# An expert tile's inner layer as one task, its gate product on VectorE, narrower causal masks

## Chip, cores and metric

The kernel runs on one core of a Trainium2 chip. The metric is device time in microseconds, the median of three runs of the whole program.

## The reference, cut to what matters

The program computes two gated layers over 2048 tokens of width 128. The first (a state-space scan and a quantised feed-forward) is not touched. The second takes the normalised tokens `xn` and computes

```
q, k, v = heads(xn @ w_attn + b_attn)          # 16 heads of 8
p = softmax(where(causal, q k^T * scale, -inf)) # per head, 2048 x 2048
s = (p v) @ w_proj + b_proj
e = argmax(softmax(xn @ Wg + bg))               # one of 8 experts per token
h = silu(xn @ W1[e] + b1[e])                    # 512 wide
g = silu((h @ W2[e] + b2[e]) * top weight)
x = x + s * g
```

The change concerns the `-inf` above the diagonal and the line with `h`.

## The kernel before

**Attention.** The 2048 rows form four groups (g = 0 to 3) of 512; the 16 heads form four quads. A unit is a group and a quad, 16 units in all (`UNITS`), those of group 3 the longest. A unit goes through two passes. In the first, TensorE makes score products of 128 rows by up to 512 keys (`max_pair`, L1627) and VectorE reduces each to its row maxima (`take_max`, L1115 and L1112); the maxima of a unit (L1122) are split into three bf16 parts on GpSimd (L755 to L758), turned by TensorE, copied by ScalarE (L1377), stored and loaded as extra rows of the query tile. In the second pass the transposed scores come with the maximum already subtracted (`key_pair`, L1651), ScalarE takes their exponentials (L1420), and TensorE multiplies them with the values (`values`, L1668). One block of 128 keys of a unit is a set: for a full set four heads, four exponentials of 512 columns.

**Masks.** For diagonal blocks the mask is added by TensorE ahead of the scores: a product of `pick` (which selects 64 rows) with `mask64` (0 or -1e30) for c = 0 and 1, each for two row halves b that run side by side, so four products of 128 columns, or of 2 x 128 where two heads share a bank (L1622 for maxima, L1646 for keys).

**Experts.** Tokens are sorted by expert into NS = 23 tiles of 128. Per tile j: its tokens are loaded and turned (L1739, L1396), the inner layer is made in two tasks of four matrix instructions each (`hidden` 2j and 2j + 1, L1746), each into the first half of a PSUM bank; `expert_bias` on VectorE (L1154) adds b1 to each half into `zb`; ScalarE takes tanh(z/2) (L1401) and then adds 1 in an Identity pass (L1403); GpSimd multiplies by z (L746), which gives 2 silu(z); TensorE makes the outer layer (`output`, L1751), VectorE halves and adds b2 (L1165), and SyncE stores the tile. GpSimd's queue also issues the four gathers of each tile's weights (L739). `th` and `zb` exist once, `hid` and the weights twice.

**Order.** `plan` makes the order of all tasks on every engine in Python ahead of the program: it keeps each task's dependencies, a price in us for each, the seven PSUM banks of a ring with their readers, and picks the next task by its earliest start and a rank (`HURRY`, with the backlog of the reading engine). Every engine executes its list strictly in this order, with semaphore waits. TensorE's score products use two row halves, values use column groups, all others the full array. The last units' maxima are taken at about 563 us; after that only keys, values and the last expert tiles are left, then each token collects its expert's result (L772, L777), and the gated result is combined and stored.

Of the kernel before, what the change touches and what calls it, by code (L numbers as in the profile page):

```python
# [19 lines left out]
ALU = mybir.AluOpType  # L20
# [65 lines left out]
def plan(units, sets, first):  # L86
# [11 lines left out]
    for j in range(NS):  # L98
        moe += [("transpose", j), ("hidden", 2 * j), ("hidden", 2 * j + 1), ("output", j)]
    prep = [("logits", 0), ("rank", 0)] + [(k, g) for g in range(2, G) for k in ("k", "q", "v")]  # L100
# [5 lines left out]
        "dve": [[("normalise", u) for u in range(nu)], [("bias", g) for g in GROUPS],  # L106
                [("expert_out", j) for j in range(NS)], [("expert_bias", j) for j in range(2 * NS)],
                [(f"parts_{k}", g) for g in range(2, G) for k in "kq"], [("value_bias", g) for g in range(2, G)],
# [9 lines left out]
               [("load_slots", j) for j in range(NS)], [("store_out", j) for j in range(NS)]],  # L118
        "pool": [[("parts_of_max", u) for u in range(nu)], [("expert_hidden", j) for j in range(NS)],
                 [("scatter", t) for t in range(T)] + [("weights", n) for n in range(4 * NS)], [("gather", 0)]],  # L120
# [11 lines left out]
    def needs(task):  # L132
# [17 lines left out]
        if kind == "take":  # L150
# [18 lines left out]
            "experts": lambda: ([], 1.6, 0.1),  # L169
            "expert_bias": lambda: ([("hidden", n)] + ([("expert_hidden", n // 2 - 1)] if n >= 2 else []), 0.43, 0.1),  # L170
            "expert_hidden": lambda: ([("tanh", n)] + ([("output", n - 2)] if n >= 2 else []), 1.3, 0.1),
            "expert_out": lambda: ([("output", n)] + ([("store_out", n - 2)] if n >= 2 else []), 0.3, 0.1),
# [5 lines left out]
            "load_slots": lambda: ([("transpose", n - 2) if n >= 2 else ("scatter", T - 1)], 0.6, 2.2),  # L178
            "copy_slots": lambda: ([("transpose", n)] + ([("hidden", 2 * n - 3)] if n >= 2 else []), 0.3, 0.1),
            "tanh": lambda: ([("expert_bias", 2 * n + 1)], 1.3, 0.1),  # L180
            "store_out": lambda: ([("expert_out", n)], 0.6, 2.5),
# [10 lines left out]
            "transpose": lambda: ([("load_slots", n), ("pv", LATER["expert", 0] + LATER["expert", 1] * n // 2)], 0.3, 0.2),  # L192
            "hidden": lambda: ([("copy_slots", n // 2), ("weights", 4 * (n // 2) + 3)], 0.6, 0.2),
            "output": lambda: ([("expert_hidden", n)], 1.1, 0.2),
# [12 lines left out]
    def scores(task, start):  # L207

        kind, n = task
        if kind == "max":  # L210
            u, i, c, jj = max_list[n]
            w, nh, own = GN if c < units[u][0] else MAX_W[i], 1 if jj is not None else 2, c == units[u][0]
            used = [0, 1]
        else:
            s, heads = key_list[2 * n]
            w, nh, own, used = cols(s), len(heads), diagonal[s], [0, 1]
        now, until = start, list(halves)
        for width in ([nh * P] * 2 if own else []) + [w] * nh:
# [73 lines left out]
def build(nc, a, out):  # L292
    ctx = ExitStack()
    with ctx:
# [129 lines left out]
        ssm_pe = sem("ssm_pe"); ssm_dve = sem("ssm_dve")  # L424
        mean_ready = sem("mean_ready"); sq_ready = sem("sq_ready"); scale_ready = sem("scale_ready"); xn_ready = sem("xn_ready"); table_ready = sem("table_ready"); dn_ready = sem("dn_ready"); unit_ready = sem("unit_ready"); dskip_ready = sem("dskip_ready"); tanh_ready = sem("tanh_ready"); th_ready = sem("th_ready")
        xn2_tr = sem("xn2_tr"); xt2_ready = sem("xt2_ready")
# [171 lines left out]
        def _(pool):  # L598
# [141 lines left out]

            def expert_hidden(j):

                pool.wait_ge(th_ready, j + 1)
                if j >= 2:
                    pool.wait_ge(y_done, j - 1)
                pool.tensor_tensor(hid[:, j % 2, :], th[:, :], zb[:, :], ALU.mult).then_inc(hid_ready, 1)  # L746

            def parts_of_max(u):
# [11 lines left out]
            for kind, n in order["pool"]:  # L760
                if kind == "scatter":
                    scatter(n)
                elif kind == "parts_of_max":
                    parts_of_max(n)
                elif kind == "weights":
                    expert_weights(n)
                elif kind == "expert_hidden":
                    expert_hidden(n)
            for b in range(2):
# [12 lines left out]
        def _(dve):  # L782
# [362 lines left out]

            def expert_bias(n):

                j, half = n // 2, n % 2
                b, cc = j % 2, slice(2 * half, 2 * half + 2)
                dve.wait_ge(hid_done, n + 1)  # L1150
                dve.wait_ge(ew_in[b], 64 * (j // 2 + 1))
                if j >= 1:
                    dve.wait_ge(hid_ready, j)
                dve.tensor_tensor(zb.rearrange("p (c n) -> p c n", c=4)[:, cc, :],  # L1154
                                  bank[ring_bank["hidden", n]][:, 0:2 * P].rearrange("p (c n) -> p c n", c=2),
                                  b1e[:, b, cc].unsqueeze(2).broadcast_to([P, 2, P]), ALU.add).then_inc(z_ready, 1)

# [23 lines left out]
            for kind, n in order["dve"]:  # L1181
# [14 lines left out]
                elif kind == "choose":  # L1196
                    choose_expert()
                elif kind == "ranks":
                    read_ranks()
                elif kind == "totals":  # L1200
                    totals(pre, sh, 1)
                    totals(sh, pre, 2)
                elif kind == "tiles":
                    totals(pre, sh, 4)
                    totals(sh, pre, 8)
                    expert_tiles(pre)
                elif kind == "ends":
                    expert_ends()
                elif kind == "slots":
                    token_slots()  # L1210
                elif kind == "experts":
                    tile_experts()
                elif kind == "expert_bias":
                    expert_bias(n)
                elif kind == "expert_out":
# [8 lines left out]
        def _(act):  # L1224
# [167 lines left out]
            def copy_slots(j):  # L1392
                act.wait_ge(xs_tr, j + 1)
                if j >= 2:
                    act.wait_ge(hid_done, 2 * (j - 1))
                act.copy(xst[:, j % 2, :], bank[ring_bank["transpose", j]][:, 0:P]).then_inc(xst_ready, 1)  # L1396

            def expert_tanh(j):

                act.wait_ge(z_ready, 2 * (j + 1))  # L1400
                act.activation(th[:, :], zb[:, :], ACT.Tanh, scale=0.5).then_inc(tanh_ready, 1)  # L1401
                act.wait_ge(tanh_ready, j + 1)
                act.activation(th[:, :], th[:, :], ACT.Identity, bias=1.0).then_inc(th_ready, 1)  # L1403

# [38 lines left out]
        def _(pe):  # L1443
# [161 lines left out]
            def max_pair(e):  # L1605
# [11 lines left out]
                if cc == g:  # L1617
                    for c in range(2):
                        for b in range(2):
                            rows = slice(HALF * b, HALF * b + HALF)  # L1620
                            at_end = pair[:, b, 0:len(heads) * w].rearrange("p (h n) -> p h n", h=len(heads))[:, :, w - P:w]
                            pe.matmul(at_end, pick[rows, c, :], mask64[rows, 0, c:c + 1, :].broadcast_to([HALF, len(heads), P]),  # L1622
                                      start=c == 0, stop=False, skip_group_check=True)
# [7 lines left out]
            def key_pair(n):  # L1631
# [69 lines left out]
            def job(kind, n):  # L1701
# [38 lines left out]
                elif kind == "hidden":  # L1740
                    j, half = n // 2, n % 2
# [85 lines left out]
```

## Time and profile before

| | us |
|---|---|
| median of 3 runs | 639.43 (637.94 to 641.04) |
| profiled execution, own time | 643.89 |
| its span, first to last instruction | 641.9 |
| TensorE matmul busy | 534.5 (83%) |
| VectorE busy | 518.0 (81%) |
| ScalarE busy | 424.3 (66%) |
| GpSimd busy | 256.0 (40%) |

Busy shares are averages over stages with different limits, so the windows of the trace are the ones to compare. A busy TensorE includes the pipelined tail of its instructions: two products that overlap are counted once, and a product's duration is longer than the time until the next can start. In the timeline, repeated instructions are merged into one row with their count, from the first start to the last end.

### The profile page before, as it was taken

The numbers are of one execution on the slowest core, as the hardware profiler recorded it, in microseconds if no ns is written. First come the engines' busy times: TensorE is split into PE (matmuls) and PEld (weight loads), VectorE is DVE, ScalarE is ACT, GpSimd is POOL, SyncE is SP. The second block draws the span as 40 slices with busy tenths as digits, with TensorE's granted clock in tenths as the row PEclk, the third lists the DMA queues.
The fourth block names the chain that finished last, engine by engine and source line by source line (L and its number), as shares of the span: only waits on it lengthen the run. The fifth ranks groups of instructions, "written<-read, shape, count | busy, mean of one in ns | idle before, by whom it ended". The sixth has DMA issues, their size and how long they took to land.

```text
span 641.9 us, 13364 instructions
## 1 busy us (share of the span) xinstructions
PE 534.5 (83%) x4678; PEld 252.4 (39%) x4678; DVE 518.0 (81%) x827; ACT 424.3 (66%) x953; POOL 256.0 (40%) x344
## 2 busy tenths in 40 slices
PE   0336877678888898898899998999999999999995
PEld 0224555456624432334334343433533433423232
DVE  3899999979769989889999999999998898911024
ACT  5773447271350566874778777777787778699993
POOL 1844887810045500001234543453453353431660
PEclk9987898899779999999999999999999999999997
DMA  5400000032211430003212322232232232210112
GB/s 140 130 2 1 1 2 0 12 110 98 68 46 54 108 99 9 11 16 109 64 49 65 82 69 48 70 84 51 67 82 51 58 89 52 63 44 6 40 33 65
DMA packets 33324, 36.06 MB, mean 56 GB/s; under 512 B 6808, under 2 KB 25752, under 8 KB 33256
## 3 DMA queue, kind: packets, MB, share of 16 engines
q1 hardware_dynamic: 26174, 19.04, 10.5%
q0 software_dynamic: 6176, 15.72, 9.8%
q8 instruction: 40, 0.66, 0.4%
q10 hardware_dynamic: 912, 0.46, 0.2%
q14 instruction: 22, 0.18, 0.1%
HBM read 26.75 MB, written 8.45 MB: 55 GB/s over the span
## 4 chain that ended last, share of the span: by engine, by line
PE 41%; DVE 28%; ACT 12%; issue 7%; POOL 5%; SPq 3%; DMA 3%; DVEq 0%; ACTq 0%; POOLq 0%
DVE pmax L1115 13%; PE psum L1668 12%; ACT pt L1420 10%; PE psum L1651 6%; PE psum L1627 6%; PE psum L1746 3%; PE psum L1751 3%; PE psum L1646 2%; PE psum L1622 2%; SPq L521 2%; SPq L564 1%; DMA qa_mem<-negmax_scratch 1%; ACT tmp L1230 1%; PE psum L1723 1%; DVE mlp_mem L956 1%
## 5 line engine op out<-in xcount | busy, mean ns | idle before, releaser
L1420 ACT ACTIVATE pt<-psum 128x512 f32<-128x512 f32 (+2 forms) x576 | 290.9, 597 | 100.4 <-PE psum L1651 97.2
L1115 DVE TENSOR_REDUCE pmax<-psum 128x2 f32<-128x1024 f32 (+1 forms) x256 | 291.7, 1186 | 25.7 <-PE psum L1627 24.3
L1668 PE MATMUL psum<-pt,v 128*9 128x512 f32 (+3 forms) x1280 | 147.8, 536 | 0.0
L1651 PE MATMUL psum<-qa_mem,ka_mem 59*128 59x512 bf16 (+3 forms) x640 | 107.0, 354 | 11.3 <-ACT pt L1420 8.1
L1627 PE MATMUL psum<-ka_mem,qa_mem 56*128 56x512 bf16 (+3 forms) x640 | 106.4, 352 | 6.8 <-DVE pmax L1115 4.5
L739 POOL DMA_INDIRECT mlp_mem<-in_L_ffn_W,widx x46 | 44.8, 975 | 75.8 <-DVE wgu_mem L1165 67.9
L746 POOL TENSOR_TENSOR mlp_mem<-xt 128x512 f32<-128x512 f32 x23 | 29.3, 1273 | 84.8 <-ACT xt L1403 84.8
L1651 PEld LDWEIGHTS psum<-qa_mem,ka_mem 59*128 59x128 bf16 x640 | 33.6, 95 | 63.9 <-ACT pt L1420 31.1
L1627 PEld LDWEIGHTS psum<-ka_mem,qa_mem 56*128 56x128 bf16 x640 | 33.8, 94 | 57.2 <-DVE pmax L1115 26.4
L755 POOL CAST nparts<-nmax 128x16 bf16<-128x16 f32 x16 | 4.1, 256 | 114.2 <-DVE nmax L1122 114.2
L1646 PE MATMUL psum<-mask,pick 64*128 64x128 bf16 (+1 forms) x384 | 31.9, 244 | 6.5 <-ACT pt L1420 5.1
L1668 PEld LDWEIGHTS psum<-pt,v 128*9 128x9 f32 x1280 | 19.7, 89 | 41.6 <-issue 29.0
L1112 DVE TENSOR_REDUCE pmax<-psum 128x4 f32<-128x1024 f32 (+1 forms) x32 | 29.8, 954 | 2.9 <-PE psum L1627 2.8
L1646 PEld LDWEIGHTS psum<-mask,pick 64*128 64x128 bf16 x384 | 14.5, 96 | 44.1 <-ACT pt L1420 28.7
L1616 PE MATMUL psum<-pick,identb 64*128 64x256 bf16 x288 | 25.4, 282 | 7.6 <-DVE pmax L1115 4.9
L1622 PE MATMUL psum<-mask,pick 64*128 64x128 bf16 (+1 forms) x384 | 30.7, 236 | 1.1 <-DVE pmax L1115 0.7
L1746 PE MATMUL psum<-wgu_mem,mlp_mem 128*128 128x128 f32 x184 | 27.9, 291 | 0.4 <-ACT wgu_mem L1396 0.4
L1377 ACT COPY nmt<-psum 12x512 bf16<-12x512 bf16 x16 | 9.0, 563 | 28.9 <-PE psum L1707 28.8
L1165 DVE SCALAR_TENSOR_TENSOR wgu_mem<-psum,wgu_mem 128x128 f32<-128x128 f32 x23 | 6.6, 286 | 26.2 <-PE psum L1751 26.2
L1751 PE MATMUL psum<-mlp_mem 128*128 128x128 f32 x184 | 26.5, 287 | 0.8 <-ACT pt L1420 0.5
L1450 PE MATMUL psum<-wt,xqt 128*128 128x352 f32 x64 | 26.0, 536 | 1.2 <-ACT xqt L1258 0.7
L1746 PEld LDWEIGHTS psum<-wgu_mem,mlp_mem 128*128 128x128 f32 x184 | 22.7, 191 | 8.7 <-issue 5.7
(276 smaller groups left out, 805.0 us busy)
## 6 DMA issues: line engine op xcount, KB each, us to landing
qk_scratch<-xqt SPq DMA_DIRECT2D x8, 384.0 KB, 2.5
ka_mem<-qk_scratch SPq DMA_DIRECT2D x16, 192.0 KB
qa_mem<-qk_scratch SPq DMA_DIRECT2D x64, 48.0 KB
moe_in<-zero SPq DMA_DIRECT2D x23, 64.0 KB, 1.6
wgu_mem<-moe_in SPq DMA_DIRECT2D x23, 64.0 KB, 2.3
moe_out<-wgu_mem SPq DMA_DIRECT2D x23, 64.0 KB, 1.5
x<-in_L_attn_hidden_states SPq DMA_DIRECT2D x4, 256.0 KB, 5.6
out_dram<-x SPq DMA_DIRECT2D x4, 256.0 KB, 2.3
```

Source lines behind the costliest of these rows:

```text
L739: pool.indirect_dma_start(out=dst[:, b, :], out_offset=None, in_=src, in_offset=by).then_inc(ew_in[b], 16)
L746: pool.tensor_tensor(hid[:, j % 2, :], th[:, :], zb[:, :], ALU.mult).then_inc(hid_ready, 1)
L1112: dve.tensor_reduce(pmax[:, u % 2, i:n:TG, cc:cc + 1], pair[:, :, 0:2 * w].rearrange("p b (h n) -> p b h n", h=2), X, ALU.max).then_inc(ma ...
L1115: dve.tensor_reduce(pmax[:, u % 2, TG * jj + i:n:2 * TG, cc:cc + 1], pair[:, :, 0:w], X, ALU.max).then_inc(max_taken, 1)
L1420: act.activation(prob[:, at:at + nh, off:GN], src, ACT.Exp).then_inc(p_ready, 1)
L1622: pe.matmul(at_end, pick[rows, c, :], mask64[rows, 0, c:c + 1, :].broadcast_to([HALF, len(heads), P]), start=c == 0, stop=False, skip_grou ...
L1627: ins = pe.matmul(pair[:, b, n * w:(n + 1) * w], qa[rows, 2 * q + h, i * P:(i + 1) * P], ka[rows, cc, 2 * q + h, 0:w], start=cc < g, stop= ...
L1646: pe.matmul(scores[b][:, :, 0:P], pick[rows, c, :], mask64[rows, 1, c:c + 1, :].broadcast_to([HALF, nh, P]), start=c == 0, stop=False, ski ...
L1651: ins = pe.matmul(scores[b][:, i, :], ka[rows, kt // TG, 2 * q + j, kt % TG * P:(kt % TG + 1) * P], qa[rows, 2 * q + j, off:GN], start=kt ...
L1668: ins = pe.matmul(bank[6][32 * j:32 * j + V1, off:GN], v9[:, kt, HQ * q + j, :], prob[:, HQ * (s % 3) + j, off:GN], start=(kt == 0), stop= ...
L1746: ins = pe.matmul(dst[:, tiles[cc]], w1c[:, 2 * half + cc, :], xst[:, j % 2, :], start=True, stop=True)
L1751: ins = pe.matmul(dst[:, 0:D], hid[:, b, tl], w2e[:, b, tl], start=(cc == 0), stop=(cc == 3))
```

## The change

The two `hidden` tasks of a tile become one of eight matrix instructions into a whole bank, and the two bias additions one of 512 columns. The Identity pass on ScalarE goes; the product moves from GpSimd to VectorE as one instruction that computes (th + 1) * z. Of the two mask products of each row half, the one whose mask has 64 columns of zeros alone is cut to the other 64 (for keys the full one now comes first, since it opens the bank). The planner gets the new tasks, dependencies and prices; its rules and its other constants stay. Since the order is made from them anew, other tasks may change places too.

```diff
     for j in range(NS):
-        moe += [("transpose", j), ("hidden", 2 * j), ("hidden", 2 * j + 1), ("output", j)]
+        moe += [("transpose", j), ("hidden", j), ("output", j)]
...
-                [("expert_out", j) for j in range(NS)], [("expert_bias", j) for j in range(2 * NS)],
+                [("expert_out", j) for j in range(NS)], [("expert_hidden", j) for j in range(NS)], [("expert_bias", j) for j in range(NS)],
...
-        "pool": [[("parts_of_max", u) for u in range(nu)], [("expert_hidden", j) for j in range(NS)],
+        "pool": [[("parts_of_max", u) for u in range(nu)],
...
-            "expert_bias": lambda: ([("hidden", n)] + ([("expert_hidden", n // 2 - 1)] if n >= 2 else []), 0.43, 0.1),
-            "expert_hidden": lambda: ([("tanh", n)] + ([("output", n - 2)] if n >= 2 else []), 1.3, 0.1),
+            "expert_bias": lambda: ([("hidden", n)] + ([("expert_hidden", n - 1)] if n >= 1 else []), 0.7, 0.1),
+            "expert_hidden": lambda: ([("tanh", n)] + ([("output", n - 2)] if n >= 2 else []), 0.7, 0.1),
...
-            "tanh": lambda: ([("expert_bias", 2 * n + 1)], 1.3, 0.1),
+            "tanh": lambda: ([("expert_bias", n)], 0.65, 0.1),
...
-            "hidden": lambda: ([("copy_slots", n // 2), ("weights", 4 * (n // 2) + 3)], 0.6, 0.2),
+            "hidden": lambda: ([("copy_slots", n), ("weights", 4 * n + 3)], 1.2, 0.2),
...
-        for width in ([nh * P] * 2 if own else []) + [w] * nh:
+        for width in ([nh * P, nh * P // 2] if own else []) + [w] * nh:
...
-            def expert_hidden(j):
-
-                pool.wait_ge(th_ready, j + 1)
-                if j >= 2:
-                    pool.wait_ge(y_done, j - 1)
-                pool.tensor_tensor(hid[:, j % 2, :], th[:, :], zb[:, :], ALU.mult).then_inc(hid_ready, 1)
...
-                dve.tensor_tensor(zb.rearrange("p (c n) -> p c n", c=4)[:, cc, :],
-                                  bank[ring_bank["hidden", n]][:, 0:2 * P].rearrange("p (c n) -> p c n", c=2),
-                                  b1e[:, b, cc].unsqueeze(2).broadcast_to([P, 2, P]), ALU.add).then_inc(z_ready, 1)
+                dve.tensor_tensor(zb.rearrange("p (c n) -> p c n", c=4), bank[ring_bank["hidden", j]].rearrange("p (c n) -> p c n", c=4),
+                                  b1e[:, b, :].unsqueeze(2).broadcast_to([P, 4, P]), ALU.add).then_inc(z_ready, 1)
+
+            def expert_hidden(j):
+
+                dve.wait_ge(th_ready, j + 1)
+                if j >= 2:
+                    dve.wait_ge(y_done, j - 1)
+                dve.scalar_tensor_tensor(out=hid[:, j % 2, :], in0=th[:, :], scalar=1.0, in1=zb[:, :],
+                                         op0=ALU.add, op1=ALU.mult).then_inc(hid_ready, 1)
...
-                act.wait_ge(z_ready, 2 * (j + 1))
-                act.activation(th[:, :], zb[:, :], ACT.Tanh, scale=0.5).then_inc(tanh_ready, 1)
-                act.wait_ge(tanh_ready, j + 1)
-                act.activation(th[:, :], th[:, :], ACT.Identity, bias=1.0).then_inc(th_ready, 1)
+                act.wait_ge(z_ready, j + 1)
+                act.activation(th[:, :], zb[:, :], ACT.Tanh, scale=0.5).then_inc(th_ready, 1)
...
-                            pe.matmul(at_end, pick[rows, c, :], mask64[rows, 0, c:c + 1, :].broadcast_to([HALF, len(heads), P]),
+                            pe.matmul(at_end[:, :, HALF * c:P], pick[rows, c, :], mask64[rows, 0, c:c + 1, HALF * c:P].broadcast_to([HALF, len(heads), P - HALF * c]),
                                       start=c == 0, stop=False, skip_group_check=True)
...
-                    for c in range(2):
+                    for c in (1, 0):
                         for b in range(2):
-                            rows = slice(HALF * b, HALF * b + HALF)
-                            pe.matmul(scores[b][:, :, 0:P], pick[rows, c, :], mask64[rows, 1, c:c + 1, :].broadcast_to([HALF, nh, P]),
-                                      start=c == 0, stop=False, skip_group_check=True)
+                            rows, to = slice(HALF * b, HALF * b + HALF), HALF * (1 + c)
+                            pe.matmul(scores[b][:, :, 0:to], pick[rows, c, :], mask64[rows, 1, c:c + 1, 0:to].broadcast_to([HALF, nh, to]),
+                                      start=c == 1, stop=False, skip_group_check=True)
...
-                    j, half = n // 2, n % 2
-                    pe.wait_ge(ew_in[j % 2], 64 * (j // 2 + 1))
-                    pe.wait_ge(xst_ready, j + 1)
-                    w1c = w1[:, j % 2, :].rearrange("p (c n) -> p c n", c=4)
-                    for cc in range(2):
-                        ins = pe.matmul(dst[:, tiles[cc]], w1c[:, 2 * half + cc, :], xst[:, j % 2, :], start=True, stop=True)
+                    pe.wait_ge(ew_in[b], 64 * (n // 2 + 1))
+                    pe.wait_ge(xst_ready, n + 1)
+                    for tl in tiles:
+                        ins = pe.matmul(dst[:, tl], w1[:, b, tl], xst[:, b, :], start=True, stop=True)
                     ins.then_inc(hid_done, 1)
```

## Rows read from the trace of the kernel before

**Rows 1.** The page: busy us (share of the span) and instructions of each engine
```profile
PE 534.5 (83%) x4678; PEld 252.4 (39%) x4678; DVE 518.0 (81%) x827; ACT 424.3 (66%) x953; POOL 256.0 (40%) x344
```

**Rows 2.** Windows: us, busy us (count) of PE PEld DVE ACT POOL, then clock, DMA
```profile
160.00:200.00 40.00, 35.39 (x383) 19.37 (x378) 28.93 (x69) 14.68 (x30) 12.89 (x16) 0.79 0.20 61
...
320.00:566.00 246.00, 234.39 (x2121) 100.87 (x2117) 225.93 (x281) 184.98 (x372) 109.76 (x134) 1.00 0.26 65
566.00:625.00 59.00, 54.69 (x509) 17.82 (x508) 6.95 (x20) 58.29 (x126) 24.35 (x25) 1.00 0.10 27
```

**Rows 3.** Timeline at the last maximum: start us, us, engine, line, operation
```profile
562.89 0.18 DVE L1122 TENSOR_REDUCE nmax<-pmax 128x16 f32<-128x16 f32 x1
```

**Rows 4.** The chain that ended last by line, 320 to 566 and 566 to 625 us
```profile
by line: DVE pmax L1115 21.3%; PE psum L1668 19.6%; PE psum L1627 12.3%; PE psum L1651 10.4%; PE psum L1746 6.7%; issue 6.3%; PE psum L1751 6.2%; ACT pt L1420 4.7%; PE psum L1622 3.9%; PE psum L1646 2.1%; DVE xt L1154 1.6%; PE psum L1739 0.
...
by line: ACT pt L1420 60.3%; PE psum L1668 11.1%; issue 8.7%; PE psum L1651 5.8%; PE psum L1646 4.5%; PE psum L1723 1.9%; PE psum L1751 1.9%; PE psum L1746 1.8%; ACT xt L1401 1.8%; ACT xn L1409 1.3%; ACT w L1383 0.8%; ACT wgu_mem L1396 0.6%
```

**Rows 5.** Waits, 320 to 566 us: who waited for whom, us in total, times, longest
```profile
ACT pt L1420 <- PE psum L1651: 54.3, 89, 1.2
...
DVE pmax L1115 <- PE psum L1627: 13.1, 26, 1.8
```

**Rows 6.** Timeline of the last stage; L1420's busy us (count) from 566 to 625 us
```profile
568.71 13.98 ACT L1420 ACTIVATE pt<-psum 128x512 f32<-128x512 f32 x30
...
570.30 0.60 PE L1651 MATMUL psum<-qa_mem,ka_mem 59*128 59x512 bf16 x4
...
571.81 0.88 PE L1651 MATMUL psum<-qa_mem,ka_mem 59*128 59x512 bf16 x4
...
566.00:625.00 59.00, 52.79 (x113) 1.00 0.10 27
```

**Rows 7.** Groups by line and shape, count | busy us, mean ns | idle before
```profile
L746 POOL TENSOR_TENSOR mlp_mem<-xt 128x512 f32<-128x512 f32 x23 | 29.3, 1273 | 84.8 <-ACT xt L1403 84.8
...
L1403 ACT ACTIVATE xt<-xt 128x512 f32<-128x512 f32 x23 | 14.5, 630 | 0.7
...
L1143 DVE TENSOR_TENSOR up<-psum,bvp 128x512 f32<-128x512 f32 x4 | 2.7, 687 | 4.7 <-PE psum L1723 4.7
```

**Rows 8.** Windows of L1403 alone: ScalarE busy us (count)
```profile
566.00:600.00 34.00, 1.26 (x2) 1.00 0.06 16
```

**Rows 9.** Timeline of the end: VectorE beside GpSimd's products, then alone
```profile
619.31 4.48 POOL L777 TENSOR_TENSOR tmp<-tmp,lsmall 128x512 f32<-128x512 f32 x4 [1.56 <-DMA tmp<-moe_out,slot]
...
621.75 1.15 DVE L1172 SCALAR_TENSOR_TENSOR tmp<-xn,tmp 128x512 f32<-128x512 f32 x1 [1.48 <-ACT xn L1409]
...
627.03 0.69 DVE L1179 SCALAR_TENSOR_TENSOR x<-tmp,x 128x512 f32<-128x512 f32 x1
```

**Rows 10.** Timeline: both bias additions, inner-layer loads, one bias addition alone
```profile
442.89 0.75 DVE L1154 TENSOR_TENSOR xt<-psum,b1e 128x256 f32<-128x256 f32 x2
...
393.48 0.97 PEld L1746 LDWEIGHTS psum<-wgu_mem,mlp_mem 128*128 128x128 f32 x8 [0.23 <-issue]
...
554.29 0.41 DVE L1154 TENSOR_TENSOR xt<-psum,b1e 128x256 f32<-128x256 f32 x1
```

**Rows 11.** Timeline of mask blocks of keys: one head, then two heads
```profile
577.98 0.14 PEld L1646 LDWEIGHTS psum<-mask,pick 64*128 64x128 bf16 x4 [0.41 <-ACT pt L1420]
578.01 0.29 PE L1646 MATMUL psum<-mask,pick 64*128 64x128 bf16 x4
...
578.12 0.40 PE L1651 MATMUL psum<-qa_mem,ka_mem 59*128 59x512 bf16 x2
...
446.61 0.39 PE L1646 MATMUL psum<-mask,pick 64*128 64x256 bf16 x4
...
446.84 1.20 PE L1651 MATMUL psum<-qa_mem,ka_mem 59*128 59x128 bf16 x8
```

**Rows 12.** Windows 140 to 566 us of the maxima's masks (L1622), then the keys' (L1646)
```profile
140.00:566.00 426.00, 30.73 (x384) 15.60 (x384) 0.98 0.24 65
...
140.00:566.00 426.00, 24.19 (x288) 11.30 (x288) 0.98 0.24 65
```

More of the change, by code:

```diff
@@ L178, in needs @@
             "load_slots": lambda: ([("transpose", n - 2) if n >= 2 else ("scatter", T - 1)], 0.6, 2.2),
-            "copy_slots": lambda: ([("transpose", n)] + ([("hidden", 2 * n - 3)] if n >= 2 else []), 0.3, 0.1),
-            "tanh": lambda: ([("expert_bias", 2 * n + 1)], 1.3, 0.1),
+            "copy_slots": lambda: ([("transpose", n)] + ([("hidden", n - 2)] if n >= 2 else []), 0.3, 0.1),
+            "tanh": lambda: ([("expert_bias", n)], 0.65, 0.1),
             "store_out": lambda: ([("expert_out", n)], 0.6, 2.5),
@@ L424, in build @@
         ssm_pe = sem("ssm_pe"); ssm_dve = sem("ssm_dve")
-        mean_ready = sem("mean_ready"); sq_ready = sem("sq_ready"); scale_ready = sem("scale_ready"); xn_ready = sem("xn_ready"); table_ready = sem("table_ready"); dn_ready = sem("dn_ready"); unit_ready = sem("unit_ready"); dskip_ready = sem("dskip_ready"); tanh_ready = sem("tanh_ready"); th_ready = sem("th_ready")
+        mean_ready = sem("mean_ready"); sq_ready = sem("sq_ready"); scale_ready = sem("scale_ready"); xn_ready = sem("xn_ready"); table_ready = sem("table_ready"); dn_ready = sem("dn_ready"); unit_ready = sem("unit_ready"); dskip_ready = sem("dskip_ready"); th_ready = sem("th_ready")
         xn2_tr = sem("xn2_tr"); xt2_ready = sem("xt2_ready")
@@ L766, in _ @@
                     expert_weights(n)
-                elif kind == "expert_hidden":
-                    expert_hidden(n)
             for b in range(2):
@@ L1144, in add_bias, with expert_bias @@
                                   bvp[:, 1:2, :].broadcast_to([P, TG, D]), ALU.add).then_inc(s1_ready, 1)
-            def expert_bias(n):
-                j, half = n // 2, n % 2
-                b, cc = j % 2, slice(2 * half, 2 * half + 2)
-                dve.wait_ge(hid_done, n + 1)
+            def expert_bias(j):
+                b = j % 2
+                dve.wait_ge(hid_done, j + 1)
                 dve.wait_ge(ew_in[b], 64 * (j // 2 + 1))
@@ L1214, in _ @@
                     expert_bias(n)
+                elif kind == "expert_hidden":
+                    expert_hidden(n)
                 elif kind == "expert_out":
@@ L1394, in copy_slots @@
                 if j >= 2:
-                    act.wait_ge(hid_done, 2 * (j - 1))
+                    act.wait_ge(hid_done, j - 1)
                 act.copy(xst[:, j % 2, :], bank[ring_bank["transpose", j]][:, 0:P]).then_inc(xst_ready, 1)
             def expert_tanh(j):
-                act.wait_ge(z_ready, 2 * (j + 1))
-                act.activation(th[:, :], zb[:, :], ACT.Tanh, scale=0.5).then_inc(tanh_ready, 1)
-                act.wait_ge(tanh_ready, j + 1)
-                act.activation(th[:, :], th[:, :], ACT.Identity, bias=1.0).then_inc(th_ready, 1)
+                act.wait_ge(z_ready, j + 1)
+                act.activation(th[:, :], zb[:, :], ACT.Tanh, scale=0.5).then_inc(th_ready, 1)
             def expert_gate(g):
@@ L1740, in job @@
                 elif kind == "hidden":
-                    j, half = n // 2, n % 2
-                    pe.wait_ge(ew_in[j % 2], 64 * (j // 2 + 1))
-                    pe.wait_ge(xst_ready, j + 1)
-                    w1c = w1[:, j % 2, :].rearrange("p (c n) -> p c n", c=4)
-                    for cc in range(2):
-                        ins = pe.matmul(dst[:, tiles[cc]], w1c[:, 2 * half + cc, :], xst[:, j % 2, :], start=True, stop=True)
+                    pe.wait_ge(ew_in[b], 64 * (n // 2 + 1))
+                    pe.wait_ge(xst_ready, n + 1)
+                    for tl in tiles:
+                        ins = pe.matmul(dst[:, tl], w1[:, b, tl], xst[:, b, :], start=True, stop=True)
                     ins.then_inc(hid_done, 1)
```

## The prediction

> **What bounds the kernel now.** I first read the page's busy shares: TensorE 534.5 us, VectorE 518.0 us, ScalarE 424.3 us of a span of 641.9 us [rows 1]. None of them alone explains the span, so I cut it by stage [rows 2]. From 320 to 566 us attention units of long rows, their maxima and the expert tiles run side by side: TensorE is busy 234.4 of 246 us (95%), VectorE 225.9 (92%), ScalarE 185.0 (75%). At 562.89 us the last maximum of a unit is taken [rows 3]; from 566 to 625 us VectorE has 7.0 us of work, ScalarE 58.3 of 59 us (99%), TensorE 54.7 (93%). So there are two regimes, and the chain of waits agrees [rows 4]: in the first TensorE's lines hold most of it (L1668, L1627, L1651, L1746, L1751 and the masks together about 61%) and the reductions of L1115 21.3%; in the second the exponentials of L1420 hold 60.3%. The list of waits of the first stage gives the same order [rows 5]: ScalarE waits 54.3 us for score products, VectorE only 13.1 us for maximum products.
>
> What one set of keys costs in each regime matters below. In the second, 30 exponentials take 13.98 us, 0.466 us each, four to a set: 1.86 us a set. TensorE could turn a set over in 1.51 us (570.30 to 571.81, two pairs of score products and one of values) [rows 6].
>
> **The expert layer.** Removed on ScalarE: 23 Identity passes of 630 ns (L1403), 14.5 us; on GpSimd: 23 products of 1,273 ns (L746), 29.3 us [rows 7]. ScalarE has 25% idle up to 566 us, so those before it buy nothing directly. Two lie between 566 and 600 us [rows 8], where ScalarE is the limit: 2 x 0.63 = 1.3 us gained. GpSimd's products are on no visible path; GpSimd's queue behind them (weight fetches, parts of a maximum) gets freer, which I price at nothing, since it idles 84.8 us ahead of them, waiting for ScalarE [rows 7].
>
> Added on VectorE: 23 scalar_tensor_tensor over 128x512 f32 from two SBUF tiles. The kernel has the same shape at its end: 0.69 us alone (L1179 at 627.03), 1.15 us (L1172 at 621.75) while GpSimd runs its own products from 619.31 to 623.79 [rows 9]. After the change no GpSimd product runs in the expert stage, so I take 0.69: 23 x 0.69 = 15.9 us, with 1.15 as the upper end (26.5 us). The two bias additions of a tile take 0.75 us together (442.89) [rows 10]; one over 512 columns out of PSUM costs 687 ns (L1143) [rows 7], so 23 x 0.06 = 1.4 us come back. VectorE's net is +14.5 us, of which 21 tiles, 13.2 us, fall before the last maximum.
>
> The Trainium skill, VectorE: DVE Perf Modes, section on the TRN2 errata, gives an fp32 tensor_tensor of N columns as (N+151)/0.96 ns, an estimate of 691 ns here; GPSIMD Engine Reference, Specifications, says that engine's SBUF interfaces are shared with VectorE for instructions with two SBUF inputs. That rule speaks against the move if the descriptor writing of the weight fetches counts as contention; by it the sum for VectorE would be nearer 26 than 16 us. For GpSimd's own products the trace agrees (1.15 us); of descriptors beside such an instruction no row here tells.
>
> The new product waits for the tanh, in order on VectorE: behind it stand the reductions of L1115, and behind these the banks that TensorE wants next. If the order puts the product too early, each miss stalls reductions for part of a 0.63 us tanh; 23 whole ones would be 14.5 us. The planner now counts this dependency, so I take zero of that and keep it for the upper side.
>
> **Does VectorE's 13.2 us reach the end?** Its share would be (225.9 + about 12.6)/246 = 97% if the stage kept its length. I expect it to grow instead, the last maximum coming at 566 to 578 us rather than 563. TensorE has other work for that time: from 566 to 625 us 113 exponentials follow, some 30 sets, about two units of 16 [rows 6], and the order lets their score products run as soon as their unit's maxima are stored. A set moved ahead costs 1.51 us of TensorE and takes 1.86 us off the ScalarE-bound tail. So the longer stage is paid by a shorter tail. Bounds: a gain of nothing, or the whole 13.2 us. The chain gives L1115 and L1154 about 23%, which by proportion would be 3.0 us; the freedom just described pulls that down, and I take +1.0.
>
> **The masks.** A diagonal product is preceded by four mask products; now one pair of the two covers half the columns. With one head the four take 0.11 us (578.01 to 578.12, where the next product starts), and their four weight loads 0.14; with two heads they take 0.23 us (446.61 to 446.84) with as many loads [rows 11]. So with one head the loads already keep pace and narrower products may save nothing, or a quarter of 0.11 us; with two heads a quarter of 0.23, 0.055 us. Each unit has four blocks of one head and two of two heads for its maxima, and as many for its keys. Before 566 us lie all 384 products of L1622, 16 units' maxima, and 288 of L1646, 12 units' keys [rows 12]: 28 x 2 x 0.055 = 3.1 us, up to 28 x (0.11 + 4 x 0.0275) = 6.2 us. Some lie between 160 and 200 us, where TensorE waits at a clock of 0.79 [rows 2], so I take 2.6. The 96 products after 566 us are hidden behind ScalarE: nothing.
>
> The Trainium skill, TensorE: Matmul & The Clock Gate, section LDWEIGHTS, says a load takes columns/1.2 ns, 107 ns for 128, whatever the rows; by it even the two-head blocks would hardly gain. The rows show four loads in 0.14 us, two row halves side by side, so the trace speaks for the saving with two heads.
>
> **One task for both halves.** Eight products stay eight (their loads at 393.48 [rows 10]). Both halves are already adjacent in most tiles; in two they are apart (one of them has its bias addition alone at 554.29), and a switch to this kind of product costs 0.23 us of issue [rows 10]. I count 2 x 0.23 = 0.5 us. It holds one bank of 512 columns instead of two, which helps the ring of seven; that and the shorter way from bias to output I price at zero, with up to 3 us of luck.
>
> **Sum** against the profiled run: 643.9 us with 641.9 span. Masks -2.6, join -0.5, ScalarE's tail -1.3, VectorE +1.0: -3.4 us, 640.5. That run is 0.7% above the median of 639.43, so the forecast for the median is 639.43 x 640.5/643.9 = **636.0 us**.
>
> **Rivals.** (1) *Nothing reaches the end.* The narrower masks stay behind the weight loads, or the gain is eaten by reductions that come late: only ScalarE's 1.3 us less 1.0 remain, 639 us. For it: loads at the same pace as the one-head products. Against it: the two-head rows.
> (2) *VectorE becomes the limit.* Its share stays at the present 92% because products of the expert layer wait in its queue and the reductions behind them hold banks. The stage then takes (225.9 + 12.6)/0.918 = 259.8 us, 13.8 more, and TensorE, its banks full of unread maxima, fills little of it. It decides once TensorE's idle time in the stage, now 11.6 us, grows faster than 0.5 us per tile. With two thirds lost: +9.2 - 4.4 = +4.8, 644 us; all lost, 649 us. For it: 92% beside 13.1 us of waiting leaves VectorE little room. Against it: the backlog of two units.
> (3) *The new order fits better than the sum.* The whole order is planned anew. The upper mask value (-6.2), no charge for VectorE, and 2 us from the free bank: -10.0, 629.5 us. For it: 12 us of idle TensorE to win. Against it: nothing in the rows promises it.
> (4) *TensorE's clock.* It stood at 0.79 between 160 and 200 us [rows 2] around waits; fewer mask columns could lengthen a half-speed stretch. [...]
>
> **Chances.** Forecast 0.43, with its own range of 632.5 to 638.5, of which 0.26 lies on the faster side of 0.5% and 0.17 within it; rival 1 0.22; rival 2 0.18, of which 0.02 stays within; rival 3 0.17. About what a measurement of this kernel can tell from no change is 0.5%, 3.2 us, thus below 636.2 or above 642.6. Faster 0.26 + 0.17 = 0.43; slower 0.16; the same 0.17 + 0.22 + 0.02 = 0.41. The range takes most of rival 3 and the mild half of rival 2: 630 to 643.5, leaving out under 0.2.
>
> **What would show it.** The product on VectorE at 0.69 us and not 1.15; the last maximum between 566 and 578 us and a tail shorter by as much; VectorE at 95% or more in the stage with no longer waits; a two-head mask block starting its successor 0.17 us after it and a one-head block still near 0.11; no L746 and ScalarE less busy by 14 us. It is wrong if TensorE's share in the stage falls below 93%, or if the tail starts later without getting shorter.

## The result and the profile after

The changed kernel takes 636.62 us (median of 20 runs, 634.79 to 639.23) against 642.07 us of the kernel before in 20 runs of its own; the ratio is **0.9933**, 95% interval 0.9910 to 0.9957, so 4.3 us or 0.7% faster. The forecast was 636.0 us against a median of 639.43, a ratio of 0.9946, inside the interval. As the experiments show, the total came out near in part by luck.

The profiled execution after has a span of 634.7 us and takes 636.5. Its page and its windows (as in [rows 1] and [rows 2]; the columns are the same):

```profile
PE 521.2 (82%) x4678; PEld 244.1 (38%) x4678; DVE 529.1 (83%) x827; ACT 410.4 (65%) x930; POOL 226.5 (36%) x321
```

```profile
160.00:200.00 40.00, 33.68 (x406) 19.09 (x408) 32.29 (x73) 14.66 (x30) 12.14 (x20) 0.91 0.20 58
...
320.00:566.00 246.00, 229.99 (x2073) 97.59 (x2067) 225.73 (x271) 175.50 (x358) 84.31 (x108) 0.99 0.27 66
566.00:625.00 59.00, 52.79 (x564) 17.71 (x560) 18.64 (x39) 53.45 (x116) 21.36 (x28) 1.00 0.13 35
```

Against [rows 1], TensorE is busy 13.3 us less, VectorE 11.1 more, ScalarE 13.9 less, GpSimd 29.5 less. The span fell by 7.2 us, more than the ratio says. Part of that may be TensorE's clock: in the window from 160 to 200 us it was granted 0.79 in the profiled execution before and 0.91 here. This is not the new order's doing: runs 2 and 5 below share one order, and their profiled executions were granted 0.79 and 0.91 there. The executions of the kernel before differ in clock too: in 31 of them timed beside the last experiments, those with a mean clock of 0.975 or more took mostly 637 to 639 us, those under 0.965 took 642 to 645. Single profiles are therefore read for what happens inside a stage, and medians for the total.

The last maximum of a unit (as [rows 3]), and the same two windows of both kernels cut at the two times of the last maximum, 563 and 576 us; first the changed kernel, then the one before:

```profile
575.78 0.18 DVE L1113 TENSOR_REDUCE nmax<-pmax 128x16 f32<-128x16 f32 x1
```

```profile
320.00:563.00 243.00, 227.18 (x2041) 95.95 (x2035) 222.89 (x267) 173.58 (x354) 84.31 (x108) 0.99 0.27 67
563.00:576.00 13.00, 12.49 (x148) 5.74 (x150) 11.83 (x16) 8.73 (x19) 1.00 (x4) 1.00 0.04 10
```

```profile
320.00:563.00 243.00, 231.39 (x2102) 100.15 (x2101) 225.86 (x281) 181.98 (x365) 107.29 (x129) 1.00 0.26 65
563.00:576.00 13.00, 12.58 (x95) 3.27 (x90) 0.93 (x3) 12.73 (x28) 4.49 (x8) 1.00 0.19 50
```

The stage of the maxima grew by 12.9 us, from 562.9 to 575.8, and what follows, up to the end of the span, shrank from 79.0 to 58.9 us. From 320 to 563 us VectorE's share is 91.7% (222.9 of 243), a little under the 92.9% before. TensorE fell from 231.4 to 227.2 us busy, ScalarE from 182.0 to 173.6. From 563 to 576 us VectorE works 11.8 us where it worked 0.9.

The chain by line in the same two windows as [rows 4], and the two waits of [rows 5]:

```profile
by line: DVE pmax L1106 24.3%; PE psum L1665 19.4%; PE psum L1648 10.5%; PE psum L1624 10.2%; issue 7.2%; PE psum L1741 7.2%; PE psum L1746 5.8%; ACT pt L1417 3.9%; PE psum L1619 2.7%; DVE mlp_mem L1152 2.4%; PE psum L1643 1.7%; DVE xt L114
...
by line: ACT pt L1417 37.3%; PE psum L1665 24.9%; PE psum L1648 9.2%; issue 7.5%; PE psum L1643 4.9%; ACT zz L1389 3.6%; ACT xn L1406 2.4%; PE psum L1619 2.1%; PE psum L1710 2.1%; PE psum L1624 2.1%; PE psum L1746 2.0%; PE psum L1720 1.8%; 
```

```profile
ACT pt L1417 <- PE psum L1648: 56.3, 92, 1.4
...
DVE pmax L1106 <- PE psum L1624: 10.2, 17, 1.9
```

The reductions' share of the chain rose from 21.3% to 24.3%, and the new product (L1152) has 2.4% of it. In the last stage ScalarE's exponentials fell from 60.3% to 37.3%, because the window now begins while maxima are still made.

The groups that answer to [rows 7] (one bias addition, the new product, the tanh that is left), and four rows of the timeline (start, duration):

```profile
L1144 DVE TENSOR_TENSOR xt<-psum,b1e 128x512 f32<-128x512 f32 x23 | 15.7, 685 | 4.0 <-PE psum L1741 3.7
L1152 DVE SCALAR_TENSOR_TENSOR mlp_mem<-xt 128x512 f32<-128x512 f32 x23 | 15.7, 684 | 0.0
...
L1400 ACT ACTIVATE xt<-xt 128x512 f32<-128x512 f32 x23 | 14.9, 646 | 4.4 <-DVE xt L1144 4.4
```

```profile
337.22 0.95 POOL L739 DMA_INDIRECT wgu_mem<-in_L_ffn_b,widx  x1 [0.30 <-issue]
337.23 0.71 DVE L1152 SCALAR_TENSOR_TENSOR mlp_mem<-xt 128x512 f32<-128x512 f32 x1
...
404.82 0.68 DVE L1152 SCALAR_TENSOR_TENSOR mlp_mem<-xt 128x512 f32<-128x512 f32 x1
405.42 1.22 DVE L1106 TENSOR_REDUCE pmax<-psum 128x2 f32<-128x1024 f32 x1
```

The product is shown with 684 ns, as L1179 at 627.03 in [rows 9]. The instruction behind it starts after 0.60 us (404.82 to 405.42), so in a full queue it costs about that: neighbours overlap by some 0.08 us. At 337.23 us it runs beside the issue of a weight fetch on GpSimd and takes 0.71 us; at 404.82, alone, 0.68.

### The profile page after: what moved, and what is told of

Read it like the earlier page. It is cut to its first block, busy times and chain, and to the rows that moved or that the text cites. A ratio compares the mean times of both kernels' runs of the same rounds, so it can differ in the third digit from the quotient of the medians.

```text
span 634.7 us, 13273 instructions
## 1 busy us (share of the span) xinstructions
PE 521.2 (82%) x4678; PEld 244.1 (38%) x4678; DVE 529.1 (83%) x827; ACT 410.4 (65%) x930; POOL 226.5 (36%) x321
## 4 chain that ended last, share of the span: by engine, by line
PE 45%; DVE 31%; ACT 11%; issue 7%; POOL 5%; DMA 1%; DVEq 0%; ACTq 0%; POOLq 0%
DVE pmax L1106 15%; PE psum L1665 14%; ACT pt L1417 8%; PE psum L1648 7%; PE psum L1624 7%; PE psum L1741 3%; PE psum L1746 3%; PE psum L1643 2%; PE psum L1619 2%; PE psum L1613 1%; ACT tmp L1229 1%; DVE mlp_mem L947 1%; PE psum L1447 1%; DVE mlp_mem L943 1%; DVE mlp_mem L1152 1%
## 5 line engine op out<-in xcount | busy, mean ns | idle before, releaser
L1648 PE MATMUL psum<-qa_mem,ka_mem 59*128 59x512 bf16 (+3 forms) x640 | 104.8, 349 | 11.7 <-ACT pt L1417 8.1
L1648 PEld LDWEIGHTS psum<-qa_mem,ka_mem 59*128 59x128 bf16 x640 | 32.0, 94 | 62.3 <-ACT pt L1417 34.0
L1624 PEld LDWEIGHTS psum<-ka_mem,qa_mem 56*128 56x128 bf16 x640 | 32.1, 94 | 55.3 <-DVE pmax L1106 23.3
L1643 PE MATMUL psum<-mask,pick 64*128 64x128 bf16 (+2 forms) x384 | 27.5, 220 | 8.3 <-ACT pt L1417 8.0
L1643 PEld LDWEIGHTS psum<-mask,pick 64*128 64x128 bf16 x384 | 13.9, 94 | 47.5 <-ACT pt L1417 30.5
L1619 PE MATMUL psum<-mask,pick 64*128 64x128 bf16 (+2 forms) x384 | 27.3, 218 | 1.5 <-ACT pt L1417 0.6
L1741 PE MATMUL psum<-wgu_mem,mlp_mem 128*128 128x128 f32 x184 | 26.5, 287 | 0.9 <-ACT wgu_mem L1395 0.7
L1619 PEld LDWEIGHTS psum<-mask,pick 64*128 64x128 bf16 x384 | 15.7, 94 | 28.6 <-DVE pmax L1106 13.3
L1746 PEld LDWEIGHTS psum<-mlp_mem 128*128 128x128 f32 x184 | 22.3, 191 | 7.8 <-ACT pt L1417 4.6
```

Of the source, the lines that this page charges most:

```text
L1619: pe.matmul(at_end[:, :, HALF * c:P], pick[rows, c, :], mask64[rows, 0, c:c + 1, HALF * c:P].broadcast_to([HALF, len(heads), P - HALF * c] ...
L1624: ins = pe.matmul(pair[:, b, n * w:(n + 1) * w], qa[rows, 2 * q + h, i * P:(i + 1) * P], ka[rows, cc, 2 * q + h, 0:w], start=cc < g, stop= ...
L1643: pe.matmul(scores[b][:, :, 0:to], pick[rows, c, :], mask64[rows, 1, c:c + 1, 0:to].broadcast_to([HALF, nh, to]), start=c == 1, stop=False ...
L1648: ins = pe.matmul(scores[b][:, i, :], ka[rows, kt // TG, 2 * q + j, kt % TG * P:(kt % TG + 1) * P], qa[rows, 2 * q + j, off:GN], start=kt ...
L1741: ins = pe.matmul(dst[:, tl], w1[:, b, tl], xst[:, b, :], start=True, stop=True)
L1746: ins = pe.matmul(dst[:, 0:D], hid[:, b, tl], w2e[:, b, tl], start=(cc == 0), stop=(cc == 3))
```

## Experiments

All were timed in five rounds beside the kernel before. Its medians there were 642.6 to 642.7 us, so 1% is 6.4 us, and the last column is worked out from the ratio in this way. The plain differences of the medians lie up to 1.7 us away from it: -5.0 us for run 5, +7.2 for run 7, +4.4 for run 8, -5.5 for the change. "Planned anew" means that `plan` was given the edit's tasks and prices.

| run | what it is | ratio to before | 95% interval | us |
|---|---|---|---|---|
| changed | all parts | 0.9933 | 0.9910 to 0.9957 | -4.3 |
| 1 | narrow masks, old order | 0.9963 | 0.9946 to 0.9980 | -2.4 |
| 2 | narrow masks, planned anew | 0.9885 | 0.9854 to 0.9915 | -7.4 |
| 3 | halves joined | 1.0044 | 1.0021 to 1.0067 | +2.8 |
| 4 | product on VectorE | 1.0063 | 1.0039 to 1.0087 | +4.0 |
| 5 | the order of run 2, wide masks | 0.9944 | 0.9913 to 0.9974 | -3.6 |
| 6 | changed, wide masks, its order | 0.9942 | 0.9917 to 0.9967 | -3.7 |
| 7 | product on VectorE, old order | 1.0134 | 1.0097 to 1.0171 | +8.6 |
| 8 | changed, two products | 1.0095 | 1.0058 to 1.0132 | +6.1 |
| 9 | joined and narrow masks | 1.0004 | 0.9977 to 1.0031 | +0.3 |
| 10 | product on VectorE and narrow masks | 0.9920 | 0.9885 to 0.9954 | -5.1 |
| 11 | before, other order | 1.0096 | 1.0065 to 1.0128 | +6.2 |
| 12 | changed, other order | 0.9961 | 0.9936 to 0.9987 | -2.5 |

The theory was the sum of the prediction: masks -2.6, join -0.5, ScalarE's end -1.3, VectorE +1.0. The rivals were that the masks save nothing, that VectorE is the limit, and that the new order carries the result.

### 1 and 2: the masks, in the old order and in a new one

```diff
# run 1: only the two products in max_pair and key_pair, as in the change
# run 2: run 1, and in scores():
-        for width in ([nh * P] * 2 if own else []) + [w] * nh:
+        for width in ([nh * P, nh * P // 2] if own else []) + [w] * nh:
```

> The kernel before with the narrower mask products alone; the planner isn't told, so every engine's order is that of the kernel before. My theory (two-head blocks save 0.055 us each, one-head blocks nothing, 28 unit passes before 566 us): -2.6 us, ratio 0.996, two-head block 0.17 us to its successor, one-head block still 0.11. Rival 1 (weight loads set the pace): no change, two-head block still 0.23. Rival, everything from a new order: no change here.

> The same narrower masks, and the planner's width of them halved too, so the order is planned anew. My theory: again -2.6 us, the new order adding nothing, ratio 0.996. If the order matters by itself, this differs from the run with the old order by over 1.5 us, either way.

Run 1 measured -2.4 us. Its timeline shows two blocks of one head and one of two, each with the start of the product after it (compare [rows 11]):

```profile
441.17 0.26 PE L1646 MATMUL psum<-mask,pick 64*128 64x128 bf16 x4
...
441.27 0.33 PE L1651 MATMUL psum<-qa_mem,ka_mem 59*128 59x384 bf16 x2
...
575.37 0.26 PE L1646 MATMUL psum<-mask,pick 64*128 64x128 bf16 x4
...
575.46 0.40 PE L1651 MATMUL psum<-qa_mem,ka_mem 59*128 59x512 bf16 x2
...
578.62 0.34 PE L1646 MATMUL psum<-mask,pick 64*128 64x256 bf16 x4
...
578.79 0.39 PE L1651 MATMUL psum<-qa_mem,ka_mem 59*128 59x256 bf16 x4
```

One head: 441.17 to 441.27, 0.10 us, and 575.37 to 575.46, 0.09 us. Two heads: 578.62 to 578.79, 0.17 us (0.23 before). Over all blocks of the two traces (128 of one head, 64 of two) the means are 0.12 us before and 0.09 here for one head, 0.23 and 0.17 for two. So the one-head blocks lost a quarter too, where the sum had them at nothing. By blocks that is 0.22 us a unit pass, some 6 us over the 28 passes before 566 us, the upper value of the prediction. The page of run 1's profile agrees: TensorE is busy 526.8 us instead of 534.5. Of these 6 us only 2.4 arrived at the end. They arrived where they were expected: in run 1's profile the last maximum comes at 560.2 us, 2.7 earlier, and what follows takes 78.6 us instead of 79.0.

Run 2 has the same instructions and gained 7.4 us, 5 us more, outside both intervals. The new order therefore gave as much as the narrower products or more.

### 3 and 4: the two other parts alone

```diff
# run 3: hidden, expert_bias, copy_slots and their prices as in the change; tanh, Identity,
#        GpSimd's product and its price stay
-        moe += [("transpose", j), ("hidden", 2 * j), ("hidden", 2 * j + 1), ("output", j)]
+        moe += [("transpose", j), ("hidden", j), ("output", j)]
# run 4: halves and additions as before
-        "pool": [[("parts_of_max", u) for u in range(nu)], [("expert_hidden", j) for j in range(NS)],
+        "pool": [[("parts_of_max", u) for u in range(nu)],
# ("expert_hidden" goes into "dve" at 0.7, tanh at 0.65; the Identity pass goes)
```

> The kernel before with the two halves of the inner layer as one task and one bias addition; Identity pass and GpSimd's product stay, masks wide, order planned anew. My theory: -0.5 us for two switches and -0.5 for VectorE's shorter additions, ratio 0.998 to 1.000. Rival (the freed bank and a better order carry the gain): -3 us or more.

> The kernel before with only the gate product moved to VectorE and the Identity pass gone; halves and masks as before, order planned anew. My theory: ScalarE's tail -1.3, VectorE's 15.9 us more cost +1.0 at the end: 0 to -1 us, last maximum near 576 us, tail shorter by about as much as the stage grows. Rival 2 (VectorE the limit): +5 to +10 us. Rival (the whole gain of 4 us sits here): -3 us or more.

Both came out slower, +2.8 and +4.0 us. By the single parts (-7.4 + 2.8 + 4.0) the change should give -0.6 us; it gives -4.3. The parts don't add up when each is planned anew.

### 5 and 6: order and masks apart

```diff
# run 5: the kernel before, and only
-        for width in ([nh * P] * 2 if own else []) + [w] * nh:
+        for width in ([nh * P, nh * P // 2] if own else []) + [w] * nh:
# run 6: the changed kernel, its mask products wide again, planner as in the change
```

> The kernel before with its wide masks, but planned as if the second mask product were half as wide: the order of the run with planned masks, without the narrower products. If the 5 us between the two mask runs are the order's, this is 0.992 to 0.994 of the kernel before (-4 to -5 us); if the order matters only together with the narrower products, 1.000.

> The changed kernel in its own order with the wide mask products again. My theory: +2.6 us over the changed kernel, so 0.997 of the kernel before. Rival (the changed kernel's stage is VectorE's, TensorE's savings are hidden): no difference from the changed kernel, 0.993.

Run 5 does exactly the instructions of the kernel before, in another order, and gains 3.6 us. So of run 2's 7.4 us about half are the order's, and the narrower products are worth the other half in that order (run 2 against run 5). From 320 to 563 us its TensorE is busy longer than before (231.4) and VectorE less (225.9):

```profile
320.00:563.00 243.00, 233.03 (x2088) 99.86 (x2082) 219.57 (x275) 184.69 (x371) 110.63 (x132) 1.00 0.27 67
```

Run 6 lies 0.0009 above the changed kernel, 0.6 us, and each interval holds the other's ratio; it holds a price of 2.4 us as well. In the changed kernel's company the masks' worth is not settled.

### 7 and 8: what VectorE's time costs

```diff
# run 7: the edit of run 4 in the program, but plan() still prices the product on GpSimd; then
+    moved = [one for one in order["pool"] if one[0] == "expert_hidden"]
+    order["pool"] = [one for one in order["pool"] if one[0] != "expert_hidden"]
+    order["dve"] = sorted(order["dve"] + moved, key=lambda one: began[one])
# run 8: the changed kernel
+                dve.scalar_tensor_tensor(out=spare[:, 0:512], in0=<512 columns of consts>, scalar=1.0,
+                                         in1=<512 others>, op0=ALU.add, op1=ALU.mult)
                 dve.scalar_tensor_tensor(out=hid[:, j % 2, :], in0=th[:, :], scalar=1.0, in1=zb[:, :],
```

> The kernel before, Identity pass gone, gate product on VectorE put in where the old plan had it start on GpSimd; every other task stays in the old order. It separates the price of VectorE's 15.9 us from that of a new order. If the +4 us of the run with a new order are the order's: -1 to +1 us. If they are VectorE's own (reductions come later, banks are held, TensorE has no other work in this fixed order): +4 us or more.

> The changed kernel in its own order with a second scalar_tensor_tensor of the same shape and price on constants ahead of each gate product: 15.7 us more work for VectorE with no new wait, its result unused. In a fixed order nothing can be moved to fill: if VectorE's work is free by the tail's room, +1 us; by VectorE's share of the chain in the stage (24%), +4 us; if VectorE is the limit, +12 us or more.

In run 7 all 876 tasks of TensorE and 663 of ScalarE keep their order; it costs 8.6 us (7.2 by the medians) although ScalarE has 14.5 us less to do. Its window from 320 to 563 us, and three waits of that window (engine and line, awaited, us in total, times, longest), then the last two of them in the kernel before:

```profile
320.00:563.00 243.00, 224.41 (x2006) 96.31 (x1999) 227.70 (x290) 163.68 (x332) 79.81 (x105) 1.00 0.25 64
```

```profile
ACT pt L1424 <- PE psum L1655: 73.3, 96, 1.7
PEld psum L1631 <- DVE pmax L1111: 23.9, 38, 1.2
...
PE psum L1631 <- DVE pmax L1111: 6.8, 17, 0.7
```

```profile
PEld psum L1627 <- DVE pmax L1115: 18.4, 34, 0.9
...
PE psum L1627 <- DVE pmax L1115: 2.5, 9, 0.6
```

VectorE is busy 1.8 us more than before (225.9) and TensorE 7.0 us less (231.4). VectorE never sits idle for a tanh before the last maximum, so it is not a product put too early that costs this. Products for the next maxima start late for want of a bank: the matrix instructions wait 6.8 us for the reductions instead of 2.5, their weight loads 23.9 instead of 18.4. ScalarE waits 73.3 us for its score products instead of 54.3; these stand behind the others in TensorE's list, which fits, though the trace does not single that path out. The work that I had expected TensorE to do meanwhile stands behind in a fixed list and can't come forward.

Run 8 adds 15.7 us of work to VectorE in the changed kernel with no new wait, and costs 1.62% more than the changed kernel, 10.4 us (9.8 us more than run 6, timed beside it): some two thirds of the time added arrive at the end. From 563 to 576 us VectorE is then busy 12.5 of 13 us:

```profile
320.00:563.00 243.00, 219.86 (x1942) 92.89 (x1945) 225.18 (x276) 166.54 (x340) 81.45 (x102) 0.99 0.26 66
563.00:576.00 13.00, 11.75 (x129) 5.21 (x121) 12.48 (x17) 9.09 (x19) 1.00 (x4) 1.00 0.03 8
```

The last maximum in the profiles of runs 7, 8 and 9 (run 9, described next, has join and masks but keeps the product on GpSimd):

```profile
569.80 0.18 DVE L1118 TENSOR_REDUCE nmax<-pmax 128x16 f32<-128x16 f32 x1
```

```profile
583.64 0.18 DVE L1114 TENSOR_REDUCE nmax<-pmax 128x16 f32<-128x16 f32 x1
```

```profile
558.42 0.18 DVE L1122 TENSOR_REDUCE nmax<-pmax 128x16 f32<-128x16 f32 x1
```

With the spans of these executions (645.8, 643.0 and 640.7 us) this tests the exchange that the prediction relied on, a longer stage for a shorter tail. In a fixed order it hardly takes place: run 7 has its last maximum 6.9 us later than the kernel before and a tail only 3.0 us shorter (76.0 against 79.0); run 8 has it 7.9 us later than the changed kernel and a tail of 59.4 instead of 58.9. Where the planner made a new order it does: the changed kernel has its last maximum 17.4 us later than run 9, and its tail is 58.9 us instead of 82.3. In run 4 it comes at 582.6 us with a tail of 62.6: 19.7 later, 16.4 shorter. Each is one execution.

### 9 and 10: one part left out

```diff
# run 9: run 3 with the masks and their width; run 10: run 4 with the masks and their width
```

> The changed kernel except that the Identity pass and the product on GpSimd stay: one task, one bias addition, narrow masks, planned anew. If moving the product costs 4 us or more in this company too, this is 0.983 to 0.987 of the kernel before, faster than the changed kernel (0.993). If the move is free once the halves are joined (fewer, longer additions, one bank), 0.993.

> The changed kernel except that the two halves stay two tasks with two additions. By adding the single parts (masks planned 0.9885, product moved 1.0063): 0.995. If the join is what makes the move bearable, 1.000 or more; if the join costs as it did alone (1.004), 0.990.

Run 9 is the changed kernel without the move to VectorE, and is slower than it by 0.7%; run 10 is the changed kernel without the join, and the same as it within the intervals. With the move at +8.6 us in a fixed order, +4.0 planned alone, +2.2 beside the masks (run 10 against run 2, with intervals that overlap) and -4.6 beside masks and join (the change against run 9), the same edit has been seen with both signs. What changed between these pairs besides the edit was the order, and what stood beside it.

### 11 and 12: nothing but another order

```diff
-HURRY = {..., 'wait': 0.2, ...}
+HURRY = {..., 'wait': 0.21, ...}
```

> The kernel before with one planner constant, the price of waiting, 0.21 for 0.20: the same instructions in another order (363 of TensorE's 876 tasks keep their place). It measures what an order is worth by itself. If orders matter little: within 0.3% of the kernel before. If they carry several us, as the order-only run says (0.994): off by 0.5% or more, either way.

> The changed kernel with the same constant 0.21: its instructions in another order. If orders matter little: 0.993 of the kernel before, as the changed kernel. If the changed kernel's order happened to be a good one: 0.996 to 1.000.

The kernel before becomes 6.2 us slower by this alone, the changed one 1.8 us slower than itself (0.9961 against 0.9933, with intervals that overlap). In run 11 VectorE is busy 219.2 us from 320 to 563 us and still has 8.9 of the 13 us after them to work, and its wait for products in that window is 16.4 us (13.1 in [rows 5]); the exponentials' is 54.5 (54.3). So VectorE was fed later, which accounts for 3.3 of the 6.6 us that it is short in this window:

```profile
320.00:563.00 243.00, 228.86 (x2033) 97.81 (x2031) 219.22 (x271) 179.80 (x361) 105.84 (x124) 0.99 0.26 64
563.00:576.00 13.00, 12.96 (x129) 5.69 (x127) 8.88 (x13) 10.10 (x22) 5.85 (x12) 1.00 0.24 57
```

```profile
ACT pt L1420 <- PE psum L1651: 54.5, 92, 2.1
...
DVE pmax L1115 <- PE psum L1627: 16.4, 30, 1.2
```

The same instructions thus spread over some 10 us: -3.6 us in run 5, +6.2 in run 11. Not all of this need be the order itself, since the granted clock moved too. The executions of run 11 had 0.959 in the mean against 0.967 of the kernel before beside them, those of run 5 0.972 against 0.969. At like clocks a difference stays: between 0.965 and 0.972, run 11 took 644.3 to 647.6 us and the kernel before 640.0 to 643.4; with 0.972 or more, run 5 took 637.3 us in the mean and the kernel before 639.8. Run 12's executions had 0.957, the changed kernel's own 0.969, so its 1.8 us are not shown to be the order's.

Run 2 has the lowest ratio of all, 0.9885: the masks without the rest of the change. Its interval (0.9854 to 0.9915) overlaps that of the changed kernel, so that it beats it is likely and not shown.

## Why the prediction was right, and where not

- **The masks**: the total is right, -2.6 us forecast and -2.4 in the old order, but one of its terms is not. Two-head blocks came to 0.17 us as forecast. One-head blocks were to stay near 0.11 us and save nothing; they fell from 0.12 to 0.09, so weight loads did not set their pace. The blocks saved some 6 us, and 2.4 of it arrived. That the total fits is luck between the two. Rival 1, by which nothing of this reaches the end, fell. By the Trainium skill's rule for a weight load (TensorE: Matmul & The Clock Gate, section LDWEIGHTS) the two-head blocks would hardly gain; the trace disagrees where two row halves run side by side.
- **The product's price**: right as a duration, 0.684 us against 0.69. In VectorE's queue it is nearer 0.60, and VectorE's busy time grew by 11.1 us, not by the sum's 14.5. No tanh held it up: the changed kernel's VectorE never sits idle before it, so charging nothing for such stalls was right. The Trainium skill's GPSIMD Engine Reference, Specifications, has that engine sharing its SBUF interfaces with VectorE for two SBUF inputs; beside a fetch's issue the trace shows 0.71 instead of 0.68 us, far from the 1.15 us of [rows 9].
- **The last maximum** came at 575.8 us, inside the 566 to 578 forecast, and the tail got shorter. But VectorE's share in the stage was to be 95% or more with no longer waits, and is 91.7%: from 320 to 563 us it stood idle 20.1 us instead of 17.1, though its waits for maximum products fell (10.2 us after 13.1). That its share stays was the premise of rival 2, and its 13.8 us for the longer stage is close to the 12.9 seen; what rival 2 had wrong is that TensorE would fill little of it. TensorE's share in the stage is 93.5% (230.0 of 246 us), just above the 93% named as a sign of being wrong; in runs 7 and 8 it is 92.3 and 90.5%.
- **"VectorE +1.0" failed.** The step said that TensorE has other work meanwhile, so the longer stage is paid by a shorter tail. In a fixed order the move costs 8.6 us net of ScalarE's relief, and a second product 10.4 us for 15.7, with the tail no shorter. That is 0.66 of VectorE's time at the end, not the 0.23 of the chain's share, and not the 0.08 that I took. TensorE's work is movable only for the planner. When it replans, the exchange does take place (run 4, and run 9 against the changed kernel), but alone it did not pay: the move still cost 4.0 us.
- **The join**, -0.5 us: not confirmed. +2.8 us alone and +0.8 beside the rest (the change against run 10, within the intervals), both with other orders; its own price stays open, as in no run was it made in an unchanged order. **ScalarE's -1.3 us** was not measured by itself.
- **The missing term was the order.** Rival 3 priced a better order at up to -10 us in all, but the sum itself took it as zero. Other orders moved the kernel before by -3.6 and +6.2 us. The forecast of -3.4 us and the measured -4.3 agree, as far as the runs show, by luck: a price of the product's move that was 4 to 9 us too low (-0.3 with ScalarE's part, against +4.0 and +8.6) met an order that gave about as much back. That last is an inference from runs 2 and 4 to 12; the changed kernel's instructions can't be run in the old order as a whole, since its tasks are others.
- **Rival 4**, a clock lowered by fewer mask columns: not seen; from 160 to 200 us the clock was 0.91 after 0.79, and run 1, in the old order, has the same 0.79 there as the kernel before and was faster in the median.

## What to carry to other kernels

Where a static planner makes the order, an edit's price has two parts, the instructions and the new order, and the second can be larger: a constant changed by 5% made this kernel 1% slower. Measure the edit once with the order held and once replanned, and run a few orders of the same instructions before crediting or blaming the edit. Work added to an engine that is over 90% busy in a stage was not hidden here by the freedom of its neighbour: in a fixed order two thirds of the 15.7 us added reached the end.

## What was not expected of the hardware

Mask blocks with half of their products cut to 64 columns a head let their successor start sooner, by 0.06 us with two heads and 0.03 with one, although each product still needs a new weight load of 128 columns. Such a load takes 0.09 us, yet four pass within 0.14 us in [rows 11] and within 0.11 here, so they overlap in time:

```profile
446.61 0.11 PEld L1646 LDWEIGHTS psum<-mask,pick 64*128 64x128 bf16 x4 [0.65 <-issue]
```

The granted clock differs from run to run of one kernel: 0.957 to 0.981 in the mean over 31 executions, which took 645 to 637 us, a spread larger than the change itself. Whether the clock makes the time or goes with it is not shown; a change of this size is told only by many executions of both kernels on the same chip.
